# One selective-scan mixer: a one-column product moved to another PSUM bank, an output sum split in two, and the order of work at the turn of each half

## The chip, the core and the metric

The kernel runs on one core of one Trainium2 chip. The metric is the time of one execution on the device in microseconds (us), lower is better. The core has TensorE (PE in the profile's rows, PEld its weight loads), VectorE (DVE), ScalarE (ACT), GpSimd (POOL) and SyncE (SP, which here issues the transfers). Each engine works its own instructions in order; they wait for each other on counting semaphores.

## The reference, cut to what matters

Two transformer layers over 2 x 512 tokens of width 512: attention, a linear layer, then the mixer that the change touches, then a small mixture of experts; a layer norm follows each.

```python
x = L0_attn_x                                             # (2, 512, 512)
x = layernorm(x + L0_attn(x)); x = layernorm(x + L0_ffn(x))
# mixer: 128 heads of 64 channels, state 128, 8 groups of 1024 channels
proj = x @ in_proj_w.T                                    # gate | x, B, C | dt
xBC  = silu(causal depthwise conv(xBC, 4 taps) + conv_b)
y    = ssd(x, A, B, C, D, dt)                             # chunked scan
g    = y * silu(gate)
gg   = g.reshape(b, l, 8, 1024)
g    = gg * rsqrt(mean(gg * gg, -1) + eps) * norm_w       # one norm per group
x    = layernorm(x + g @ out_w.T)
x    = layernorm(x + experts(x))
```

## The kernel before, in words

The mixer runs over 8 groups; all loops are unrolled. A group is 16 steps: `half, c = divmod(k, 8)`, the half of the group's 16 heads (8 heads, 512 channels) and the chunk of 128 tokens. Chunks 0 to 3 are one sequence, 4 to 7 the other (`CPS` = 4). Steps are numbered 0 to 15 below; step 8 is the first of the second half.

The work of a step, by engine and in its order:

- TensorE: in the first half a transpose and a product for `cb`; `project_gate` (12 products of 128 x 512 into `p_gate`); `p_inter` from the carried `state` (line 1661); one convolution input into `p_mix` (12 products; a second one in steps 0, 12, 13 and 14, for B and C); `project_out` of the step before (12 products into `p_out`); the new state (line 1675); the transposes of the next step's x into `p_flip` (line 1579); the intra-chunk product (line 1686) into `p_intra`; last, `square_sums` of the step before (line 1596), a product with one column that sums the squares of y over the partitions.
- ScalarE: half of the decay exponentials, `high_y` (the high part of y), the other half, silu of the gate, the squares of y, the first tap of the convolution (line 784), its silu when VectorE's three taps are done (line 794), a high part of weights in some steps, `keep_half` (the first half's `p_out` into `half_out`), and last `empty_x`, which copies `p_flip` into `x_tokens` (line 1731) for the next step.
- VectorE: `mean_square` (reads the one-column product), `out_halves`, the arguments of the next decay (line 1898), `y_low_part`, `out_sum`, `p_inter` times its decay and plus the skip, state times its decay (line 2007), in steps 9 and 10 `bc_high_part` (line 818), the three taps (line 806), in some steps a high part of weights (line 814), the state, `make_y` (lines 1945, 1950). In steps 0 and 8 `out_low_part` (line 1880) stands ahead of the taps.
- GpSimd: `x_to_state` (line 2121), `x_dt` (2126), `x_skip` (2099), `inv_rms` (2090) where there is one, the decay product (line 2135), `sum_squares` (2105, 2107), then low parts of weights: in steps 9 and 10 `bc_low_part` (line 830), which waits for `bc_high_part`, in steps 3 to 6 and 11 to 14 those of x and gate. In steps 0, 4, 8 and 12 the decay product and `x_skip` come first.

The norm needs the squares of both halves, so a chunk's output is summed late. The first half's `p_out` is kept in `half_out`. Two steps after a step of the second half `out_halves` adds it into `p_out`, and `out_sum` adds `p_out` times the inverse rms to `acc` and sets `p_out` free. `p_out` has one bank; so have `p_inter` and `p_flip`. The one-column product writes column 0 of `p_inter`; line 1661 therefore waits until `mean_square` has read it.

## Time and profile before

| what | value |
| --- | --- |
| time, median of 3 runs (lowest, highest) | 2163.05 us (2160.77, 2163.59) |
| the profiled execution's own time, its span | 2163.59 us, 2161.9 us |
| TensorE busy, weight loads | 2000.6 us (93%), 1537.9 us (71%) |
| VectorE, ScalarE, GpSimd busy | 1615.7 us (75%), 1410.7 us (65%), 1324.2 us (61%) |
| granted TensorE clock, mean | 0.974 of full speed |
| `p_out` products (line 102) | 1536, 407 ns each |
| VectorE taps of x (line 806) | 384, 746 ns each |
| ScalarE's copy of `x_tokens` (line 1731) | 128, 585 ns each |
| VectorE `out_halves` (line 1926), `acc` (line 1934) | 64 of 690 ns, 64 of 747 ns |
| GpSimd decay product (line 2135) | 128, 2448 ns each |

Times of instructions are counted from the start of the span. Matmuls overlap, so their busy time is read as a share and their starts as the clock of TensorE's progress. A wait in a row stands in brackets with the engine and line that ended it.

### The profile page before, as it was taken

What the parts mean: (1) busy time and instruction counts of PE and PEld (TensorE: products, weight loads), DVE (VectorE), ACT (ScalarE), POOL (GpSimd) and SP (SyncE); (2) the same over time, 40 slices, a digit from 0 to 9 for tenths busy, and PEclk for the clock granted to TensorE, in tenths of its full rate; (3) what the DMA queues carried; (4) which work ended last, traced back from release to release, by engine and by line L of the source; (5) the groups of instructions that cost most, each with busy time, mean ns of one, the idle gap of its engine ahead of it and who ended that gap; (6) DMA issues with size and microseconds to landing.
All of it is one profiled execution on the core that took longest, in us unless ns stands there. A gap on an engine that the chain in (4) does not pass through costs nothing.

```text
span 2161.9 us, 33838 instructions
## 1 busy us (share of the span) xinstructions
PE 2000.6 (93%) x11288; PEld 1537.9 (71%) x11288; DVE 1615.7 (75%) x2927; ACT 1410.7 (65%) x2692; POOL 1324.2 (61%) x1233
## 2 busy tenths in 40 slices
PE   8899996799999998999899999999999999999868
PEld 4666575677777777777777777777777777777655
DVE  5777574577887787787878877787787778777766
ACT  1566524577767777777777768776766777677621
POOL 4455240367757676767576757765876678667651
PEclk9999997899999999999999999999999999999879
DMA  4000010333223323232332222323322323222201
GB/s 166 2 0 0 1 55 20 92 97 110 77 72 104 111 66 99 72 116 74 93 103 84 83 88 94 102 65 96 98 88 79 93 88 102 66 93 83 90 14 40
DMA packets 125707, 166.05 MB, mean 77 GB/s; under 512 B 37777, under 2 KB 88977, under 8 KB 121330
## 3 DMA queue, kind: packets, MB, share of 16 engines
q1 hardware_dynamic: 125554, 164.11, 23.6%
q8 instruction: 84, 1.38, 0.3%
q14 instruction: 69, 0.57, 0.1%
HBM read 159.88 MB, written 4.20 MB: 76 GB/s over the span
## 4 chain that ended last, share of the span: by engine, by line
PE 33%; DVE 23%; POOL 15%; issue 10%; ACT 6%; SPq 0%; DMA 0%; DVEq 0%; POOLq 0%; ACTq 0%
PE p_out L102 10%; DVE conv L806 9%; PE p_gate_intra L102 7%; PE p_mix L102 6%; POOL x_dt L2126 3%; DVE w_out L1880 3%; POOL x_to_state L2121 3%; POOL x_skip L2099 3%; DVE state L2007 3%; PE p_gate_intra L1686 3%; POOL w_gate L2080 2%; PE pM L102 2%; ACT wq_t L1763 1%; DVE x_skip L2005 1%; POOL w_x L825 1%
## 5 line engine op out<-in xcount | busy, mean ns | idle before, releaser
L102 PE MATMUL p_out<-w_out,yT 128*128 128x512 f32 x1536 | 395.2, 407 | 40.6 <-DVE acc L1934 40.5
L102 PEld LDWEIGHTS p_out<-w_out,yT 128*128 128x128 f32 x1536 | 293.7, 193 | 122.6 <-issue 51.6
L2135 POOL TENSOR_TENSOR wq_t<-wq_t,cb 128x1024 f32<-128x1024 f32 x128 | 313.4, 2448 | 98.5 <-ACT wq_t L1763 98.3
L806 DVE SCALAR_TENSOR_TENSOR conv<-p_mix,unit_small,conv 128x511 f32<-128x511 f32 (+2 forms) x384 | 286.4, 746 | 109.7 <-ACT conv L784 100.5
L102 PE MATMUL p_gate_intra<-x_high,w_gate 128*128 128x512 f32 x1024 | 353.9, 407 | 5.8 <-ACT x_and_gate L1772 4.6
L102 PE MATMUL p_mix<-x_high,w_x 128*128 128x512 f32 x1024 | 353.4, 406 | 1.4 <-DVE x_low L1147 1.4
L1763 ACT ACTIVATE wq_t<-wq_t,minus_cum 128x128 f32<-128x128 f32 x1024 | 324.9, 391 | 3.6 <-DVE wq_t L1898 2.2
L794 ACT ACTIVATE x_and_gate<-conv 128x512 f32<-128x512 f32 x128 | 80.8, 631 | 272.4 <-DVE conv L806 272.2
L102 PEld LDWEIGHTS p_gate_intra<-x_high,w_gate 128*128 128x128 f32 x1024 | 194.2, 190 | 46.2 <-issue 5.8
L102 PEld LDWEIGHTS p_mix<-x_high,w_x 128*128 128x128 f32 x1024 | 193.5, 189 | 42.3 <-DVE x_low L1147 1.8
L2121 POOL TENSOR_TENSOR x_to_state<-x_tokens,group_dt_end 128x512 f32<-128x512 f32 x96 | 115.9, 1207 | 171.8 <-ACT x_tokens L1731 171.8
L2126 POOL TENSOR_TENSOR x_dt<-x_tokens,group_dt 128x512 f32<-128x512 f32 x128 | 179.0, 1398 | 45.4 <-PE p_gate_intra L1686 31.5
L1898 DVE TENSOR_TENSOR wq_t<-cum_all,group_logs 128x1024 f32<-128x1024 f32 x128 | 202.2, 1580 | 4.0 <-DMA cum_all<-cum_rows 3.7
L102 PE MATMUL p_mix<-x_low,w_x 128*128 128x512 f32 x512 | 202.2, 395 | 0.0
L102 PE MATMUL p_gate_intra<-x_low,w_gate 128*128 128x512 f32 x512 | 201.0, 393 | 0.0
L825 POOL TENSOR_TENSOR w_x<-w_raw_tiles,w_x 128x512 fp32r<-128x512 f32 x64 | 82.2, 1284 | 127.4 <-DVE w_x L814 127.4
L2099 POOL TENSOR_TENSOR x_skip<-x_and_gate,group_skip 128x512 f32<-128x512 f32 x128 | 153.7, 1201 | 4.0 <-ACT x_and_gate L794 4.0
L1686 PE MATMUL p_gate_intra<-wq_t,x_dt 128*64 128x128 f32 x2048 | 140.9, 280 | 14.3 <-POOL wq_t L2135 14.3
L1763 ACT ACT_TABLE_LOAD x118 | 151.4, 1283 | 2.1
L1772 ACT ACT_TABLE_LOAD x110 | 141.1, 1283 | 1.9
L1686 PEld LDWEIGHTS p_gate_intra<-wq_t,x_dt 128*64 128x64 f32 x2048 | 110.3, 137 | 42.4 <-issue 21.8
L1661 PE MATMUL p_inter_state<-bc_channels,state 128*128 128x128 f32 x768 | 105.3, 281 | 32.6 <-DVE mean_square L1917 19.2
(244 smaller groups left out, 4309.0 us busy)
## 6 DMA issues: line engine op xcount, KB each, us to landing
cum_all<-cum_rows SPq DMA_DIRECT2D x128, 512.0 KB, 3.7
exp_cum<-exp_rows SPq DMA_DIRECT2D x192, 128.0 KB, 3.3
w_staged<-in_w_gate SPq DMA_DIRECT2D x16, 1024.0 KB, 5.4
w_raw_tiles<-in_w_x SPq DMA_DIRECT2D x64, 256.0 KB, 3.0
w_staged<-in_w_out SPq DMA_DIRECT2D x16, 1024.0 KB, 4.9
w_raw_tiles<-in_w_bc SPq DMA_DIRECT2D x16, 256.0 KB, 5.4
x<-in_x SPq DMA_DIRECT2D x1, 2048.0 KB, 18.6
out<-x_and_gate SPq DMA_DIRECT2D x8, 256.0 KB, 2.0
```

Of the source, the lines that this page charges most:

```text
L102: last = pe.matmul(dst, left[a](k), right[b](k), start=k == 0 and n_ == 0, stop=stop and k == tiles - 1 and n_ == 2)
L806: m = dve.scalar_tensor_tensor(self.conv[:, par, back:], self.p_mix[:, bank, 0:SEQ - back], w[:, TAPS - 1 - back:TAPS - back], self.conv[: ...
L825: pool.tensor_tensor(self.wx[:, 1, j], self.raw[:, j % 2], self.wx[:, 0, j].bitcast(F32), ALU.subtract).then_inc(self.x_w_split, 1)
L1661: m = pe.matmul(p_inter[:, j * P:(j + 1) * P], state[:, 2 * j:2 * j + 2].rearrange("p h e -> p (h e)"), BC[:, 1, cols], start=True, stop=True)
L1686: m = pe.matmul(p_intra[a * HEAD_P:(a + 1) * HEAD_P, j * P:(j + 1) * P], xdt[:, h], decay[:, k % 2, h], start=True, stop=True)
L1763: m = act.activation(decay[:, k % 2, h], decay[:, k % 2, h], ACT.Exp, bias=neg[:, c, head:head + 1])
L1772: act.activation(tile_of(SG, phase, j), p_gate.rearrange("p (q t) -> p q t", t=P), ACT.Silu).then_inc(sg_done, 1)
L1898: dve.tensor_tensor(decay[:, k % 2], cumB[:], over(logs[:, 0, c, mine], P), ALU.min).then_inc(arg_done, 1)
L2099: pool.tensor_tensor(xskip[:], chunk_of(X, c // CPS, c % CPS), over(dg[:, half], P), ALU.mult).then_inc(xskip_done, 1)
L2121: pool.tensor_tensor(xs[:], xtok[:], over(dtend[:, c, mine], HEAD_P), ALU.mult).then_inc(xs_done, 1)
L2126: pool.tensor_tensor(xdt[:], xtok[:], over(dtg[:, c, mine], HEAD_P), ALU.mult).then_inc(xdt_done, 1)
L2135: pool.tensor_tensor(decay[:, k % 2], decay[:, k % 2], cb[:, c].unsqueeze(1).to_broadcast([P, UNIT_HEADS, P]), ALU.mult).then_inc(decay_do ...
```

## The change

Four edits, which need one another in part. The one-column product of `square_sums` is written to `p_flip`, not `p_inter`: the wait ahead of line 1661 goes, `square_sums` waits for `flip_out` and `flip_x` for `ms_read`. In steps 0 and 8 TensorE does the convolutions and the flip ahead of `project_out`, and ScalarE's and VectorE's split of the new `w_out` moves behind the silu and the taps. `out_halves` is dropped; `out_sum` adds `p_out` times the inverse rms to `acc`, sets `p_out` free, and then adds `half_out` times the inverse rms to `acc`. `bc_high_part` moves to the end of VectorE's steps 9 and 10; GpSimd's `bc_low_part` stays where it is. The layer norm that follows waits for `both_done`, the second accumulation's semaphore, in place of `out_free`. Left out below is only its declaration.

```diff
@@ -1575,6 +1575,7 @@
                     c = k % CHUNKS
                     src = chunk_of(X, c // CPS, c % CPS)
                     wait(pe, flip_out, step(g, k))
+                    wait(pe, ms_read, step(g, k) - (1 if c % CPS == 0 else 2))
                     for j in range(UT):
                         m = pe.transpose(p_flip[:, j * P:(j + 1) * P], src[:, j], ident[:])
                     m.then_inc(flip_done, 1)
@@ -1588,12 +1589,13 @@
                     split_product(pe, p_out[:], [lambda j, i=i: yT[:, i, j] for i in range(2)],
                                   [lambda j, i=i: wo[:, i, j] for i in range(2)], UT).then_inc(out_done, 1)
 
-                def square_sums(g, k, dst):
+                def square_sums(g, k, flips):
 
                     s = step(g, k)
                     pe.wait_ge(sq_sum, s * 2 + 2)
+                    pe.wait_ge(flip_out, flips)
                     wait(pe, ms_read, s)
-                    pe.matmul(dst[:, 0:1], ysq[:, 0], one[:], start=True, stop=True).then_inc(ms_mm, 1)
+                    pe.matmul(p_flip[:, 0:1], ysq[:, 0], one[:], start=True, stop=True).then_inc(ms_mm, 1)
 
                 def first_flip(g, k, first):
 
@@ -1633,19 +1635,16 @@
                             pe.matmul(p_mix[:, bank, P:2 * P], BC[:, 0, cols], BC[:, 1, cols],
                                       start=True, stop=True).then_inc(mix_done, 1)
                         if c == 0:
+                            project_gate(-3 if first and k == 0 else s)
+                            conv_event(*convs[0])
+                            if first and k == 0:
+                                project_gate(-2)
+                            first_flip(g, k, first)
+                            for i, e in convs[1:]:
+                                conv_event(i, e)
                             if before:
-                                project_gate(s)
                                 project_out(*before)
-                                first_flip(g, k, first)
-                                for i, e in convs:
-                                    conv_event(i, e)
                             else:
-                                project_gate(-3)
-                                conv_event(*convs[0])
-                                project_gate(-2)
-                                first_flip(g, k, first)
-                                for i, e in convs[1:]:
-                                    conv_event(i, e)
                                 project_gate(-1)
                                 project_gate(s)
                         else:
@@ -1656,7 +1655,6 @@
                             if carries(c):
                                 pe.wait_ge(state_done, n_feeds(g, k))
                                 wait(pe, skip_sum, n_carries(g, k))
-                                wait(pe, ms_read, s - 1)
                                 for j in range(UT):
                                     m = pe.matmul(p_inter[:, j * P:(j + 1) * P],
                                                   state[:, 2 * j:2 * j + 2].rearrange("p h e -> p (h e)"),
@@ -1689,17 +1687,15 @@
                         if c == CHUNKS - 1:
                             project_out(*before)
                         if before:
-                            wait(pe, skip_sum, n_carries(g, k + 1))
-                            square_sums(*before, p_inter)
+                            square_sums(*before, s + 2 if (k + 1) % CPS else s + 1)
 
                 groups(pe, group)
-                pe.wait_ge(ms_read, GROUPS * STEPS - 1)
+                pe.wait_ge(skip_sum, n_carries(GROUPS, 0))
                 experts.flip(pe, 0)
                 pe.wait_ge(state_done, n_feeds(GROUPS, 0))
                 experts.flip(pe, 1)
                 project_out(GROUPS - 1, STEPS - 1)
-                pe.wait_ge(flip_out, GROUPS * STEPS)
-                square_sums(GROUPS - 1, STEPS - 1, p_flip)
+                square_sums(GROUPS - 1, STEPS - 1, GROUPS * STEPS)
                 pe.wait_ge(ms_read, GROUPS * STEPS)
                 pe.wait_ge(taps, (TAPS - 1) * LAST_CONV)
                 pe.wait_ge(sg_done, GROUPS * STEPS)
@@ -1807,16 +1803,13 @@
                             else:
                                 silu_gate(-3)
                             empty_x(g, k)
-                            if before:
-                                act.wait_ge(out_done, s)
-                                out_high_part(g * 2 + half, half)
                             for i, e in convs:
                                 first_tap(i, *e)
                             if not before:
                                 silu_gate(-2)
                             channels_of(convs[0][1][0], convs[0][1][2], PLAN.conv_parity(k, convs[0][1][0]), s)
-                            if not before:
-                                out_high_part(g * 2 + half, half)
+                            wait(act, out_done, s)
+                            out_high_part(g * 2 + half, half)
                             if half:
                                 keep_half(*before)
                             for i, (e, _, index) in convs[1:]:
@@ -1908,31 +1901,28 @@
                     dve.tensor_tensor(yT[:, 1].rearrange("p j t -> p (j t)"), p_intra,
                                       yT[:, 0].rearrange("p j t -> p (j t)").bitcast(F32), ALU.subtract).then_inc(y_split, 1)
 
-                def mean_square(g, k, src=p_inter):
+                def mean_square(g, k):
                     half, c = divmod(k, CHUNKS)
                     dve.wait_ge(ms_mm, step(g, k) + 1)
                     if half == 0:
-                        dve.tensor_copy(ssq[:, c:c + 1], src[:, 0:1]).then_inc(ms_read, 1)
+                        dve.tensor_copy(ssq[:, c:c + 1], p_flip[:, 0:1]).then_inc(ms_read, 1)
                         return
-                    dve.tensor_scalar(mean_sq[:, c, 0:1], src[:, 0:1], ssq[:, c:c + 1], 1.0 / GROUP_W,
+                    dve.tensor_scalar(mean_sq[:, c, 0:1], p_flip[:, 0:1], ssq[:, c:c + 1], 1.0 / GROUP_W,
                                       ALU.add, ALU.mult).then_inc(ms_read, 1)
                     dve.wait_ge(ms_read, step(g, k) + 1)
                     dve.tensor_scalar(mean_sq[:, c, 1:2], mean_sq[:, c, 0:1], EPS, None, ALU.add).then_inc(ms_done, 1)
 
-                def out_halves(g, k):
-
-                    c = k % CHUNKS
-                    dve.wait_ge(out_done, step(g, k) + 1)
-                    dve.tensor_tensor(p_out[:], p_out[:], half_out[:, c], ALU.add).then_inc(halves_done, 1)
-
                 def out_sum(g, k):
 
                     c = k % CHUNKS
                     at_ = g * CHUNKS + c
-                    dve.wait_ge(halves_done, at_ + 1)
+                    dve.wait_ge(out_done, step(g, k) + 1)
                     dve.wait_ge(rms_done, at_ + 1)
                     dve.scalar_tensor_tensor(acc[:, c], p_out[:], rms[:, c:c + 1], acc[:, c],
                                              ALU.mult, ALU.add).then_inc(out_free, 1)
+                    dve.wait_ge(out_free, step(g, k) + 1)
+                    dve.scalar_tensor_tensor(acc[:, c], half_out[:, c], rms[:, c:c + 1], acc[:, c],
+                                             ALU.mult, ALU.add).then_inc(both_done, 1)
 
                 def make_y(g, k):
 
@@ -1952,7 +1942,7 @@
                 def ahead_norm(k):
 
                     for i in ahead.NORMED[k]:
-                        dve.wait_ge(out_free, step(GROUPS - 1, CHUNKS + i) + 1)
+                        dve.wait_ge(both_done, (GROUPS - 1) * CHUNKS + i + 1)
                         ahead.moments(dve, i, acc[:, i])
                         if i:
                             ahead.norm(dve, i - 1, acc[:, i - 1], ahead.norm3)
@@ -1971,8 +1961,6 @@
                         older = None if first and k < 2 else (g if k > 1 else g - 1, (k - 2) % STEPS)
                         if older:
                             mean_square(*older)
-                        if older and older[1] >= CHUNKS:
-                            out_halves(*older)
                         if c > 1 and k + 1 < STEPS:
                             arguments(s + 1, k + 1)
                         if half == 0:
@@ -2011,9 +1999,6 @@
                             decay_logs(g + 1)
                             dve.wait_ge(logs_done, g * 4 + 8)
                             arguments(s + 1, 0)
-                        if half and c in (1, 2) and not last:
-                            front.bc_high_part(dve, g * 5 + 6, c - 1)
-
                         def taps_of(events):
                             for i, (e, fill, index) in enumerate(events):
                                 if e[0] != "cb":
@@ -2026,14 +2011,12 @@
                             if last and half:
                                 ahead_norm(k)
                             continue
-                        if c == 0 and not (first and k == 0):
-                            out_low_part(g * 2 + half, half)
                         taps_of(events)
                         if 3 <= c < 3 + UT and not (last and half):
 
                             front.x_high_part(dve, g * 5 + 4 + 3 * half + (c - 3) // 2, c - 3)
-                        if first and k == 0:
-                            out_low_part(0, 0)
+                        if c == 0:
+                            out_low_part(g * 2 + half, half)
                         if feeds(c):
                             nf = n_feeds(g, k)
                             flat = state[:].rearrange("p h e -> p (h e)")
@@ -2048,20 +2031,20 @@
                         make_y(g, k)
                         if last and k >= 2 * CHUNKS - 4:
                             ahead_norm(k)
+                        if half and c in (1, 2) and not last:
+                            front.bc_high_part(dve, g * 5 + 6, c - 1)
 
                 groups(dve, group)
                 y_low_part(GROUPS - 1, STEPS - 1)
                 mean_square(GROUPS - 1, STEPS - 2)
-                out_halves(GROUPS - 1, STEPS - 2)
                 experts.low(dve, 0)
                 out_sum(GROUPS - 1, STEPS - 2)
                 experts.low(dve, 1)
-                mean_square(GROUPS - 1, STEPS - 1, p_flip)
-                out_halves(GROUPS - 1, STEPS - 1)
+                mean_square(GROUPS - 1, STEPS - 1)
                 for i in range(NORMED, CHUNKS):
                     if i == CHUNKS - 1:
                         out_sum(GROUPS - 1, STEPS - 1)
-                    dve.wait_ge(out_free, step(GROUPS - 1, CHUNKS + i) + 1)
+                    dve.wait_ge(both_done, (GROUPS - 1) * CHUNKS + i + 1)
                     ahead.moments(dve, i, acc[:, i])
                     ahead.norm(dve, i - 1, acc[:, i - 1], ahead.norm3)
                 ahead.norm(dve, CHUNKS - 1, acc[:, CHUNKS - 1], ahead.norm3)
```

## Rows read from the trace of the kernel before

**Rows 1.** Waits of TensorE: engine, line waited for: us in total, times, longest us.
```profile
PE p_out L102 <- DVE acc L1934: 40.5, 25, 3.6
PE p_inter_state L1661 <- DVE mean_square L1917: 19.2, 10, 4.4
PE p_gate_intra L1686 <- POOL wq_t L2135: 14.3, 16, 3.7
PE p_inter_state L1661 <- DVE sum_squares L1915: 13.3, 8, 1.7
```

**Rows 2.** Windows, one group long: stretch, length, busy us of each engine, clock, DMA.
```profile
1039.00:1248.00 209.00, 200.03 (x1120) 157.64 (x1120) 166.18 (x250) 153.16 (x289) 146.71 (x119) 1.00 0.28 90
```

**Rows 3.** TensorE in steps 0 and 1 (start us, us, engine, line), and a window there.
```profile
1055.38 1.13 PE L1661 MATMUL p_inter_state<-bc_channels,state 128*128 128x128 f32 x8 [1.14 <-DVE mean_square L1917]
...
1248.36 4.51 PE L102 MATMUL p_out<-w_out,yT 128*128 128x512 f32 x12 [2.94 <-DVE acc L1934]
...
1248.00:1253.00 5.00, 4.64 (x14) 3.59 (x15) 0.21 (x1) 0.00 (x0) 2.78 (x2) 0.66 0.47 157
```

**Rows 4.** Timeline of TensorE, steps 8 and 9.
```profile
1140.23 2.96 PE L102 MATMUL p_out<-w_out,yT 128*128 128x512 f32 x12
...
1148.93 0.35 PE L1596 MATMUL p_inter_state<-one_column,y_squares 128*128 128x1 f32 x2 [0.18 <-issue]
...
1153.82 1.13 PE L1661 MATMUL p_inter_state<-bc_channels,state 128*128 128x128 f32 x8 [1.65 <-DVE sum_squares L1915]
...
1162.79 0.38 PE L1596 MATMUL p_inter_state<-one_column,y_squares 128*128 128x1 f32 x2
```

**Rows 5.** Timeline of ScalarE, step 8.
```profile
1144.15 2.56 ACT L1722 ACTIVATE w_out<-w_staged,unit_small 128x512 fp32r<-128x512 f32 x4
...
1152.71 0.59 ACT L1731 ACTIVATE x_tokens<-p_flip 128x512 f32<-128x512 f32 x1
```

**Rows 6.** Timeline of four engines, steps 12 to 14.
```profile
1200.81 0.38 PE L1596 MATMUL p_inter_state<-one_column,y_squares 128*128 128x1 f32 x2
...
1207.41 2.40 POOL L2135 TENSOR_TENSOR wq_t<-wq_t,cb 128x1024 f32<-128x1024 f32 x1
...
1207.54 0.75 DVE L1934 SCALAR_TENSOR_TENSOR acc<-p_out,inv_rms,acc 128x512 f32<-128x512 f32 x1 [1.91 <-POOL inv_rms L2090]
...
1215.59 0.38 PE L1596 MATMUL p_inter_state<-one_column,y_squares 128*128 128x1 f32 x2
...
1215.90 0.58 ACT L1731 ACTIVATE x_tokens<-p_flip 128x512 f32<-128x512 f32 x1
...
1222.35 0.75 DVE L1934 SCALAR_TENSOR_TENSOR acc<-p_out,inv_rms,acc 128x512 f32<-128x512 f32 x1 [1.91 <-POOL inv_rms L2090]
```

**Rows 7.** Timeline of VectorE, step 8.
```profile
1144.90 4.47 DVE L1880 SCALAR_TENSOR_TENSOR w_out<-w_staged,unit_small,w_out 128x512 fp32r<-128x512 f32 x4 [3.74 <-ACT w_out L1722]
```

**Rows 8.** Timelines of VectorE and GpSimd, steps 9 and 10.
```profile
1160.50 0.95 DVE L818 CAST w_bc<-w_raw_tiles 128x512 fp32r<-128x512 f32 x1
...
1161.72 1.27 POOL L830 TENSOR_TENSOR w_bc<-w_raw_tiles,w_bc 128x512 fp32r<-128x512 f32 x1
1164.96 1.04 POOL L2121 TENSOR_TENSOR x_to_state<-x_tokens,group_dt_end 128x512 f32<-128x512 f32 x1 [1.97 <-ACT x_tokens L1731]
...
1168.95 0.54 POOL L2090 TENSOR_TENSOR inv_rms<-mean_square,neg_half 128x1 f32<-128x1 f32 x1
```

**Rows 9.** By line (ns min/median/max), then timelines of VectorE and GpSimd.
```profile
L1880 DVE SCALAR_TENSOR_TENSOR w_out<-w_staged,unit_small,w_out x64: 741/1026/1531, 416.6 to 1990.1; 128x512 fp32r<-128x512 f32 x64
...
L1934 DVE SCALAR_TENSOR_TENSOR acc<-p_out,inv_rms,acc x64: 735/750/753, 540.5 to 2100.0; 128x512 f32<-128x512 f32 x64
...
1157.62 2.41 POOL L2135 TENSOR_TENSOR wq_t<-wq_t,cb 128x1024 f32<-128x1024 f32 x1 [0.22 <-ACT wq_t L1763]
...
1158.35 2.23 DVE L2007 TENSOR_TENSOR state<-state,group_exps 128x512 f32<-128x512 f32 x1
...
1209.54 0.82 DVE L2007 TENSOR_TENSOR state<-state,group_exps 128x512 f32<-128x512 f32 x1
```

More of the change, by code:

```diff
@@ L1467, in mixer @@
         sq_done, ms_done, rms_done = n.sem("sq_done"), n.sem("ms_done"), n.sem("rms_done")
-        out_done, out_free, halves_done = n.sem("out_done"), n.sem("out_free"), n.sem("halves_done")
+        out_done, out_free, both_done = n.sem("out_done"), n.sem("out_free"), n.sem("both_done")
         experts = Experts(nc, n, d, keep, out, (p_inter_state, p_gate_intra, p_mix, p_flip))
```

## Prediction

> **What bounds the kernel now.** I read the page first: TensorE is busy 93% of the span, the others 61 to 75% (the table of the section on the profile). So the question is what TensorE waits for in the mixer, which is eight groups of sixteen steps and most of the time. The list of waits answers it: 40.5 us before the output projection `p_out`, released by DVE's `acc`; 32.5 us before the inter-chunk product at line 1661, released by the two forms of `mean_square`; 14.3 us before line 1686, released by POOL's decay product [rows 1]. A window that is one group long (209 us) has 200.0 us of TensorE work [rows 2]: some 9 us per group can be won, everything beyond that needs less work. Then the timeline of a group shows where the 9 us lie, and, more important here, how far behind TensorE the other engines run. I number the steps 0 to 15.
>
> At step 0 TensorE stands 2.94 us before `p_out`; there the `p_out` then takes 4.51 us, and the granted clock of the stretch is 0.66, so a part of it runs at the lower level [rows 3], where `p_out` otherwise takes 2.96 us [rows 4]. The stall is in every group, the slow `p_out` in about every other. At step 9 line 1661 waits 1.65 us for DVE [rows 4]; its twin in the first half, step 1, waits 1.14 us [rows 3].
>
> **The change, part by part.**
>
> *The one-column product moves from `p_inter` to `p_flip`.* What goes: the wait of line 1661 for `ms_read`. What comes: the product at the end of step k may not start before ScalarE has copied the next step's `x_tokens` out of `p_flip`, because the flip for step k+1 was issued just ahead of it. In twelve of sixteen steps (not 3, 7, 11, 15) that copy is ScalarE's last act of the step, behind the activation that waits for DVE's three taps. TensorE works in order, so behind the one-column product stand the whole next gate projection and convolution. In the old trace ScalarE's copy ends after TensorE's product starts: step 8 at 1153.30 against 1148.93, step 13 at 1216.48 against 1215.59 [rows 4, 5, 6]. The wait is therefore real, not hidden. It costs once what ScalarE is behind; it costs again in each step where the ring ScalarE, DVE, POOL takes longer than TensorE's own step.
>
> *Step 0 and step 8 in another order.* TensorE now does gate, convolution, flip, (second convolution in step 0), and only then `p_out`. At step 0 this puts a flip and two convolutions, over 6 us of work, ahead of `p_out`, where 2.94 us were waited: the stall goes, and every other group also sheds about 1.5 us of slow clock (4.51 against 2.96). But the old `w_out` may be overwritten only after `p_out`, and ScalarE and DVE now do it after the taps. For step 8: the flip is still at 1143.1 (gate 2.9, convolution 2.9 after 1137.4), `x_tokens` to 1144.2, first tap 0.8, three taps of 0.746 us to 1147.4, the activation 0.5, the four `w_out` scalings 2.5, the copy of the half 0.5, `x_tokens` 0.6: 1151.5 [rows 4, 5]. TensorE is ready for its one-column product at 1148.9 as before, and waits 2.5 us. DVE's four `w_out` parts (4.4 us [rows 7]) now end at 1153.1, the state copy at 1153.8, so line 1661 in step 9 starts at 1154.6 instead of 1153.82: of the 1.65 us removed nothing is left, `state_done` and the late gate projection have taken their place. At the product that ends step 9 TensorE is 1.2 us late (1164.0 against 1162.79; the taps gain 0.9 from the next part).
>
> *`bc_high_part` to the end of steps 9 and 10.* The cast (0.95 us [rows 8]) leaves the way of the taps. But POOL's matching `bc_low_part` keeps its place, at the end of POOL's step, ahead of all of POOL's next step: `x_to_state`, `x_dt`, `x_skip`, `inv_rms`, the decay product. In the old trace POOL does it at 1161.72 and is free at 1163.0, waiting for `x_tokens`. Now it starts after `make_y` and the cast, at 1165.4; with 1.3 us for itself and the old 4.5 us from `x_to_state` (1164.96) to the end of `inv_rms` (1169.49), `inv_rms` lands at 1171.2 and the decay product at 1173.6 [rows 8].
>
> *`out_halves` goes, a second accumulation comes.* Removed: 64 additions into `p_out` of 0.69 us. Added: 64 `scalar_tensor_tensor` on `half_out` and `acc`, both in SBUF. The old trace has no such row, so it has two bounds. Below: 0.74 us, the shortest of line 1880, which also has two SBUF tensors. Above: 2.23 us, what line 2007 (two SBUF tensors, the same width) takes at 1158.35, when POOL's decay product runs from 1157.62 to 1160.03; it ends 0.55 us after POOL's does. Line 1934, with one operand in PSUM, never takes more than 0.753 us [rows 9]. And the place is the bad one: in steps 10, 13 and 14 `acc` waits for `inv_rms`, and POOL's very next instruction is the decay product, 2.40 us (1207.41, while `acc` runs at 1207.54 [rows 6]). So I take the value near the upper bound there: the following DVE work is 2.1 us later (1209.81 + 0.55 less 1208.2, where `acc` ends in effect). `out_halves` stood before `acc`'s wait of 1.91 us, so taking it away returns nothing. These are ring steps: taps, POOL's low parts, `inv_rms`, `acc`, taps, where the old ring takes 14.8 us (1207.54 to 1222.35) and TensorE's step as well (1215.59 less 1200.81) [rows 6]. What the ring gains in length TensorE now pays, through the new wait.
>
> The Trainium skill, SBUF — State Buffer, section "SBUF: two separate sides", says that VectorE and GpSimd share a port pair under an exclusive lock, which a VectorE instruction with two SBUF inputs also needs against a GpSimd instruction that reads SBUF; the one that starts later stands still for the whole instruction. This trace agrees (2.23 us against 0.82 us for the same line, the second begun 0.27 us before POOL's product ends [rows 9]). By that rule the upper value holds wherever the two meet, and the sum would be the upper one below.
>
> *The last group and the end.* Without the `ms_read` wait the experts' first transposes and the last `p_out` start earlier; I put that at 1 us gained. The last group's second half has little convolution and no `bc` part: I put the second accumulations there at +1 us. Together 0.
>
> **The sum, for one group.** Second half, lateness of TensorE: 1.2 us after step 9. Step 10: `acc` at 1171.3 to 1172.0, second one to 1174.2, where `acc` ended at about 1170.3 before (`inv_rms` to 1169.49, then 0.75 [rows 8, 9]); less 0.9 for the cast the taps are 3.0 us late, and so `x_tokens` ends at 1179.7, where TensorE came to its product at about 1175.8: 3.9 us late. Steps 11 and 12: the same accumulation, partly inside DVE's old idle time before the taps: +1.5. Steps 13 and 14: +2.1 each, and +0.9 for the 1216.48 against 1215.59: 10.5 us. The next boundary gives back 2.95 (stall) + 0.75 (clock, mean) + 1.14 + 1.4 (two waits for the decay product of some 0.7 us, which a late TensorE no longer sees; on average they are 14.3 us in 16 [rows 1]), 6.2 together, and takes about 1.4 (the bank of the convolution, freed late by DVE's taps of step 15) and 2.5 (one-column products of steps 0, 1 and 4 to 6). Upper value: 10.5 - 6.2 + 3.9 = +8. With the second accumulation at its lower bound, 1.4 us less at some 3.5 places: +3. I take +7, since two of the places are certain meetings with POOL and the others are not. Seven group-long rounds: +49 us. The profiled execution is 2163.6 us (1.7 outside the span), 0.5 above the median; 2163.05 + 49 gives 2212 us.
>
> **Rivals.**
> - *The second accumulation is cheap, the rest holds* (+3 per group): 2163 + 21 = 2184 us. For it: line 2007 also has a 0.82 us execution right behind `acc` [rows 9]. Against: that one began as POOL's product ended [rows 6]. Chance 0.2.
> - *Faster.* The new wait is paid once in each half, then the ring is shorter than TensorE's step and the removed stalls stay removed. Place: steps 1 to 6, where DVE has one convolution's taps and no `acc` from step 2 on. It decides if the ring is at most TensorE's step in steps 10 to 14 too. Gain 6.2 per group less 1.4 us: 4.8 x 7 + 1 = 35 us, 2128 us; half of it, 2146 us, if the second half gives some back. Against: the ring and TensorE are already equal at 14.8 us [rows 6]. Chance 0.13.
> - *They cancel*, 2163 us. Chance 0.05.
> - *Slower still.* TensorE now stands 2 to 2.5 us in several steps; 2.94 us was enough at 1248 for a stretch at the lower clock, 1.5 us each. Two such in each of seven groups add 21 us: 2233 us. Chance 0.12.
> - *The change does not take the step 0 stall away*: `acc` ends 2.94 us after TensorE came to `p_out`, and over 6 us of work now lie ahead of it [rows 3]; under 0.05 and inside the others.
> - My forecast, 2195 to 2230 us: 0.5.
>
> **How the numbers follow.** Slower by more than 0.2% (4.3 us, about what a measurement of this kernel can tell from no change) is 0.5 + 0.2 + 0.12 = 0.82; within 0.2%: 0.05; faster: 0.13. The range starts at 2158, which leaves the faster rival out, and ends at 2245: the upper value of every term (8 x 7 = 56) with most of the slow clock. The likeliest case alone: 2195 to 2230.
>
> **What would show it.** Right: idle time of TensorE before line 1596, at steps 8, 9, 10, 12, 13 and 14, released by ScalarE's `x_tokens`; no wait for `mean_square` at line 1661; no 2.95 us before `p_out` at step 0; the added DVE instruction with a median far over 0.74 us and ends 0.5 us after POOL's decay product; `inv_rms` in step 10 later. A window of one group of about 216 us with TensorE busy still about 200. Wrong: the added instruction at 0.74 us, or TensorE idle under 9 us per group. The forecast fails most easily on the second half: if DVE reaches the taps in time, nothing of the ring is passed on.

## The result and the profile after

The changed kernel takes 2228.49 us (median of 4 runs, 2226.62 to 2230.07), the kernel before beside it 2163.32 us (4 runs): a ratio of 1.0301, 95% interval 1.0283 to 1.0318, 65 us slower. The profiled execution is 2227.83 us with a span of 2226.1.

The first view is the list of waits of TensorE after (total, times, longest), to be held against [rows 1].

```profile
engine line waited for: us in total, times, longest us
PE p_flip L1598 <- issue: 97.6, 75, 2.8
PE p_out L102 <- DVE acc L1921: 35.9, 12, 9.0
PE pKO L324 <- ACT oT L417: 10.8, 16, 1.9
PE p_gate_intra L1684 <- POOL wq_t L2118: 7.0, 1, 7.0
```

The waits before the inter-chunk product (now line 1659) are gone, and so are 15 of the 16 for the decay product. In their place TensorE stands 75 times before the one-column product, 97.6 us in all. The wait for the decay product that is left, and 22.4 of the 35.9 us before `p_out`, lie in the last group's second half; in the seven rounds before it `p_out` waits some 1.86 us in step 10 of each. "issue" says that the profile has no event for what it waits for; the timeline below has it.

Windows of both kernels show where the time lies: the seven group-long rounds from the first to the last group's start, and what follows (columns: span, busy time of PE, its weight loads, DVE, ACT and POOL with instructions, granted clock, DMA share, GB/s). First before, then after.

```profile
401.10:1874.10 1473.00, 1409.64 (x7856) 1110.70 (x7855) 1158.70 (x1736) 1075.18 (x2032) 1022.07 (x822) 1.00 0.28 90
1874.10:2161.90 287.80, 242.26 (x1278) 186.21 (x1276) 199.05 (x403) 146.70 (x299) 153.01 (x133) 0.93 0.19 63
```

```profile
400.50:1940.40 1539.90, 1428.37 (x7861) 1128.25 (x7860) 1201.80 (x1735) 1082.72 (x2032) 1013.82 (x822) 0.98 0.27 86
1940.40:2226.10 285.70, 236.46 (x1273) 182.73 (x1271) 207.65 (x403) 147.47 (x299) 153.94 (x133) 0.94 0.19 63
```

The seven rounds grow by 66.9 us, 9.6 each; the last group and the end shrink by 2.1. Of the 66.9 us, TensorE's idle time is 48.2 (63.4 to 111.5) and its busy time 18.7, at a mean granted clock of 0.98 and not 1.00: the same products, some of them slower. Over the whole execution the busy time grew by less, 13.0 us (2000.6 to 2013.6), since the last group and the end gave 5.8 back.

Inside one group the ends of ScalarE's `x_tokens` are a good clock for the later engines: each of the 75 products that waited starts about 0.1 us after one. Its starts after:

```profile
1077.99 0.58 ACT L1727 ACTIVATE x_tokens<-p_flip 128x512 f32<-128x512 f32 x1
...
1178.85 0.58 ACT L1727 ACTIVATE x_tokens<-p_flip 128x512 f32<-128x512 f32 x1
1192.15 0.60 ACT L1727 ACTIVATE x_tokens<-p_flip 128x512 f32<-128x512 f32 x1 [0.24 <-PE p_flip L1580]
1208.55 0.58 ACT L1727 ACTIVATE x_tokens<-p_flip 128x512 f32<-128x512 f32 x1
1226.99 0.57 ACT L1727 ACTIVATE x_tokens<-p_flip 128x512 f32<-128x512 f32 x1
1236.30 0.58 ACT L1727 ACTIVATE x_tokens<-p_flip 128x512 f32<-128x512 f32 x1
1253.02 0.58 ACT L1727 ACTIVATE x_tokens<-p_flip 128x512 f32<-128x512 f32 x1
1269.75 0.58 ACT L1727 ACTIVATE x_tokens<-p_flip 128x512 f32<-128x512 f32 x1
...
1296.59 0.57 ACT L1727 ACTIVATE x_tokens<-p_flip 128x512 f32<-128x512 f32 x1
```

These are steps 0, 8 to 14 and the next step 0. Before, the same copies start at 1053.68, 1152.71, 1164.31, 1176.14, 1191.78, 1201.09, 1215.90, 1230.71 and 1264.18. The differences, after less before: steps 1 to 8 +1.8 us; step 9 +1.7; step 10 +4.6; step 11 +2.8; step 12 none; steps 13 and 14 +1.9 each (16.7 against 14.8 us); from there to the next step 0 -6.6. Together +8.1 us: 218.6 against 210.5.

These are differences on ScalarE, which before ran up to 4.4 us behind TensorE. The prediction counts lateness on TensorE itself. There the one-column products of step 0, step 7, step 14 and the next step 0 start at 1050.70, 1137.23, 1230.39 and 1261.24 before, and at 1078.67, 1165.24, 1270.42 and 1297.26 after: steps 1 to 7 take as long as before, steps 8 to 14 take 12.0 us more, the turn (steps 15 and 0) 4.0 less. TensorE is busy 201.2 us of this group, as before (201.6), so all of its loss is idle time: one stretch of this group runs at the lower clock after, as one did before. Other groups have more of them than before.

Now step 8 and step 10 on each engine. TensorE in step 8, then at the start of step 10, at its end, and at the end of step 12:

```profile
1179.52 0.35 PE L1598 MATMUL p_flip<-one_column,y_squares 128*128 128x1 f32 x2 [2.77 <-issue]
...
1201.88 3.04 PE L102 MATMUL p_out<-w_out,yT 128*128 128x512 f32 x12 [1.86 <-DVE acc L1921]
1209.23 0.35 PE L1598 MATMUL p_flip<-one_column,y_squares 128*128 128x1 f32 x2 [2.00 <-issue]
...
1236.97 0.35 PE L1598 MATMUL p_flip<-one_column,y_squares 128*128 128x1 f32 x2 [2.02 <-issue]
```

Each one-column product starts 0.09 to 0.10 us after an `x_tokens` ends (1178.85 + 0.58, 1208.55 + 0.58, 1236.30 + 0.58). VectorE and GpSimd around step 10 (`half_out` is named `attn` in the profile, and `wq_t<-wq_t,cb` on POOL is the decay product):

```profile
1194.59 0.42 DVE L818 CAST w_bc<-w_raw_tiles 128x512 fp32r<-128x512 f32 x1
...
1200.98 0.75 DVE L1921 SCALAR_TENSOR_TENSOR acc<-p_out,inv_rms,acc 128x512 f32<-128x512 f32 x1 [2.91 <-POOL inv_rms L2073]
1201.77 1.99 DVE L1924 SCALAR_TENSOR_TENSOR acc<-attn,inv_rms,acc 128x512 f32<-128x512 f32 x1
...
1205.61 2.31 DVE L806 SCALAR_TENSOR_TENSOR conv<-p_mix,unit_small,conv 128x511 f32<-128x511 f32 x3
```

```profile
1195.09 1.29 POOL L830 TENSOR_TENSOR w_bc<-w_raw_tiles,w_bc 128x512 fp32r<-128x512 f32 x1 [7.34 <-DVE w_bc L818]
1196.34 2.03 POOL L2104 TENSOR_TENSOR x_to_state<-x_tokens,group_dt_end 128x512 f32<-128x512 f32 x1
...
1200.34 0.54 POOL L2073 TENSOR_TENSOR inv_rms<-mean_square,neg_half 128x1 f32<-128x1 f32 x1
1200.85 2.36 POOL L2118 TENSOR_TENSOR wq_t<-wq_t,cb 128x1024 f32<-128x1024 f32 x1
```

Read them as one chain: GpSimd idles 7.34 us for the late cast (of which only the part from 1192.75, when `x_tokens` is there, holds anything up), does `bc_low_part` (1.29), only then `x_to_state` and, at 1200.34, `inv_rms`; `acc` waits 2.91 us for it; the second accumulation starts beside the decay product and ends at 1203.76, 0.55 us after that one (1203.21); the taps end at 1207.92, the silu and `x_tokens` follow, and TensorE's one-column product is the last link.

### The profile page after: what moved, and what is told of

Same layout as the page of the kernel before. It is cut to its first block, busy times and chain, and to the rows that moved or that the text cites. A ratio compares the mean times of both kernels' runs of the same rounds, so it can differ in the third digit from the quotient of the medians.

```text
span 2226.1 us, 33932 instructions
## 1 busy us (share of the span) xinstructions
PE 2013.6 (90%) x11288; PEld 1551.8 (70%) x11288; DVE 1667.5 (75%) x2927; ACT 1419.0 (64%) x2692; POOL 1316.8 (59%) x1233
## 4 chain that ended last, share of the span: by engine, by line
PE 59%; issue 11%; POOL 8%; DVE 6%; ACT 4%; SPq 0%; DMA 0%; POOLq 0%; DVEq 0%; ACTq 0%
PE p_mix L102 16%; PE p_gate_intra L102 13%; PE p_out L102 12%; PE p_gate_intra L1684 5%; PE p_inter_state L1673 3%; PE p_inter_state L1659 3%; PE p_flip L1580 2%; DVE conv L806 2%; PE pM L102 2%; POOL wq_t L2118 1%; POOL x_to_state L2104 1%; PE p_flip L1598 1%; POOL x_skip L2082 1%; ACT w_out L1718 1%; POOL x_dt L2109 1%
## 5 line engine op out<-in xcount | busy, mean ns | idle before, releaser
L102 PE MATMUL p_out<-w_out,yT 128*128 128x512 f32 x1536 | 389.5, 403 | 35.9 <-DVE acc L1921 35.9
L102 PE MATMUL p_gate_intra<-x_high,w_gate 128*128 128x512 f32 x1024 | 371.2, 425 | 5.6 <-ACT x_and_gate L1768 4.5
L102 PEld LDWEIGHTS p_gate_intra<-x_high,w_gate 128*128 128x128 f32 x1024 | 204.7, 200 | 49.3 <-issue 5.7
L1891 DVE TENSOR_TENSOR wq_t<-cum_all,group_logs 128x1024 f32<-128x1024 f32 x128 | 211.5, 1652 | 3.9 <-DMA cum_all<-cum_rows 3.7
L102 PE MATMUL p_gate_intra<-x_low,w_gate 128*128 128x512 f32 x512 | 210.6, 411 | 0.0
L2104 POOL TENSOR_TENSOR x_to_state<-x_tokens,group_dt_end 128x512 f32<-128x512 f32 x96 | 128.6, 1340 | 125.3 <-ACT x_tokens L1727 125.3
L2109 POOL TENSOR_TENSOR x_dt<-x_tokens,group_dt 128x512 f32<-128x512 f32 x128 | 156.9, 1226 | 37.5 <-PE p_gate_intra L1684 33.2
L2082 POOL TENSOR_TENSOR x_skip<-x_and_gate,group_skip 128x512 f32<-128x512 f32 x128 | 160.9, 1257 | 4.0 <-ACT x_and_gate L794 4.0
L784 ACT ACTIVATE conv<-p_mix,unit_small 128x512 f32<-128x512 f32 x128 | 99.6, 778 | 87.0 <-PE p_mix L102 86.8
L1924 DVE SCALAR_TENSOR_TENSOR acc<-attn,inv_rms,acc 128x512 f32<-128x512 f32 x64 | 138.0, 2156 | 2.3
```

What stands on the lines that cost most here:

```text
L102: last = pe.matmul(dst, left[a](k), right[b](k), start=k == 0 and n_ == 0, stop=stop and k == tiles - 1 and n_ == 2)
L784: act.activation(self.conv[:, par], self.p_mix[:, bank], ACT.Identity, bias=w[:, TAPS:TAPS + 1], scale=w[:, TAPS - 1:TAPS]).then_inc(self. ...
L1891: dve.tensor_tensor(decay[:, k % 2], cumB[:], over(logs[:, 0, c, mine], P), ALU.min).then_inc(arg_done, 1)
L1924: dve.scalar_tensor_tensor(acc[:, c], half_out[:, c], rms[:, c:c + 1], acc[:, c], ALU.mult, ALU.add).then_inc(both_done, 1)
L2082: pool.tensor_tensor(xskip[:], chunk_of(X, c // CPS, c % CPS), over(dg[:, half], P), ALU.mult).then_inc(xskip_done, 1)
L2104: pool.tensor_tensor(xs[:], xtok[:], over(dtend[:, c, mine], HEAD_P), ALU.mult).then_inc(xs_done, 1)
```

## The experiments

Twelve kernels, in three sets of four; the kernel before ran beside each set at 2166.6, 2162.7 and 2161.7 us. Ratios are to it; a difference between runs of two sets is that of their ratios times 2163 us.

| run | what it is | us | ratio (95%) |
| --- | --- | --- | --- |
| e1 | product alone | 2223.0 | 1.0266 (1.0247 to 1.0285) |
| e2 | order alone | 2106.8 | 0.9723 (0.9707 to 0.9740) |
| e3 | second accumulation alone | 2224.1 | 1.0260 (1.0243 to 1.0277) |
| e4 | late cast alone | 2181.5 | 1.0069 (1.0053 to 1.0086) |
| e5 | as e3, operand in PSUM | 2195.9 | 1.0150 (1.0128 to 1.0173) |
| e6 | all four, `x_tokens` first | 2231.3 | 1.0318 (1.0301 to 1.0336) |
| e7 | product and order | 2142.1 | 0.9900 (0.9867 to 0.9933) |
| e8 | order, earlier mean square | 2103.1 | 0.9726 (0.9710 to 0.9742) |
| e9 | as e3, behind the taps | 2179.7 | 1.0084 (1.0062 to 1.0105) |
| e10 | all but the second accumulation | 2166.4 | 1.0026 (1.0005 to 1.0047) |
| e11 | all but the product | 2198.4 | 1.0172 (1.0149 to 1.0194) |
| e12 | all four, sum behind the taps | 2181.4 | 1.0090 (1.0067 to 1.0112) |

**The four parts alone (e1 to e4).** Each is one part of the diff of the change, nothing else. Of each, the lines that carry it:

```diff
# e1
-                    pe.matmul(dst[:, 0:1], ysq[:, 0], one[:], start=True, stop=True).then_inc(ms_mm, 1)
+                    pe.matmul(p_flip[:, 0:1], ysq[:, 0], one[:], start=True, stop=True).then_inc(ms_mm, 1)
...
# e2
+                            for i, e in convs[1:]:
+                                conv_event(i, e)
                             if before:
                                 project_out(*before)
...
# e3
-                    dve.tensor_tensor(p_out[:], p_out[:], half_out[:, c], ALU.add).then_inc(halves_done, 1)
+                    dve.scalar_tensor_tensor(acc[:, c], half_out[:, c], rms[:, c:c + 1], acc[:, c],
+                                             ALU.mult, ALU.add).then_inc(both_done, 1)
...
# e4
-                            front.bc_high_part(dve, g * 5 + 6, c - 1)
...
                         if last and k >= 2 * CHUNKS - 4:
                             ahead_norm(k)
+                        if half and c in (1, 2) and not last:
+                            front.bc_high_part(dve, g * 5 + 6, c - 1)
```

e1: 

> Only the one-column product moved to p_flip, everything else as before. Theory A (the new wait for x_tokens passes on what the ring of VectorE and GpSimd is late, and costs little itself): some 3 us per group, 2180 us, with idle time before the one-column product of 20 to 40 us in all. Rival B (the new wait is the whole loss): 2220 us or more. Rival C (the new wait is hidden once the removed wait at line 1661 is counted): 2163 us or less.

e2: 

> Only the new order of steps 0 and 8. Theory A: the 2.95 us before p_out at step 0 go, with the slow p_out of every other group, and nothing of size comes: 2150 us (2140 to 2158). Rival D (ScalarE's and VectorE's later split of w_out makes step 1 and 9 late by as much): 2163 us within 4.

e3: 

> Only the second accumulation in place of out_halves. Theory A (the added instruction stands behind GpSimd's decay product, 2.1 us later each time in the steps where VectorE has no slack): 2185 to 2200 us, its mean near 2.1 us; half of that if VectorE's lateness does not reach TensorE without the new wait. Rival E (it is as cheap as the one it replaces): 2163 us, mean near 0.75 us.

e4: 

> Only bc_high_part at the end of steps 9 and 10. Theory A (GpSimd's bc_low_part, still ahead of its next step, is late and with it inv_rms, acc and p_out): +2 us per group, 2175 us. Rival F (the cast out of the way of the taps is a gain and GpSimd has the slack): 2158 to 2163 us.

Measured, against 2166.6: +56, -60, +57, +15 us. The sum is +68, the whole change +65: the parts nearly add. Of the theories that I held, only e4's met what was measured. e1 landed in its rival B (the new wait is the whole loss, 2220 us or more), e2 and e3 outside both of theirs. The one-column product costs over three times the 17 us that I had put, the second accumulation about twice its 22 to 37, and the order gives 60 us where I expected 13. TensorE's waits in e2:

```profile
PE p_inter_state L1658 <- DVE sum_squares L1909: 13.4, 8, 1.7
PE p_inter_state L1658 <- DVE mean_square L1911: 11.4, 3, 4.4
PE p_gate_intra L1683 <- POOL wq_t L2127: 10.8, 16, 3.3
PE pKO L324 <- ACT oT L417: 10.8, 16, 1.9
PE p_out L102 <- DVE acc L1928: 10.4, 4, 3.7
```

In e1, ScalarE and then TensorE at the end of a step 0:

```profile
1064.13 0.63 ACT L794 ACTIVATE x_and_gate<-conv 128x512 f32<-128x512 f32 x1 [1.71 <-DVE conv L806]
1066.30 0.63 ACT L794 ACTIVATE bc_channels<-conv 128x512 f32<-128x512 f32 x1 [1.53 <-DVE conv L806]
1066.84 0.58 ACT L1730 ACTIVATE x_tokens<-p_flip 128x512 f32<-128x512 f32 x1
```

```profile
1067.51 0.35 PE L1598 MATMUL p_flip<-one_column,y_squares 128*128 128x1 f32 x2 [3.58 <-issue]
```

There the convolutions stand last in TensorE's step, ScalarE has to wait for the taps of both before it comes to `x_tokens`, and the one-column product, 3.58 us late, has every product of the next step behind it. In step 8 of the same group it is 4.66 us. The waits before the one-column product are 80.1 us in all, against the 32.5 us that went before line 1661 [rows 1]. The clock adds to it: the profiled executions differ by 39 us in TensorE's idle time and by 14 us in its busy time (2000.6 to 2014.9), and e1's granted clock is 0.955 to 0.964 in its runs, where the kernel before has 0.971 to 0.975.

In e2 the wait before `p_out` fell from 40.5 us in 25 places [rows 1] to 10.4 in 4. A group in e2 takes 202.1 us (`x_tokens` of step 0 at 1032.12 and 1234.25) of the 210.5 before, with TensorE busy 199: nearly all of the 9 us that [rows 2] leave. Over the whole execution TensorE's idle time fell by 43 us and its busy time by 13 (2000.6 to 1987.3).

**Is it the operand or the place? (e5, e9)** e5 reads `p_out` (PSUM) a second time, so it leaves `half_out` out of the sum; e9 is e3 with the same instruction behind the taps. Both are shown against e3, cut to the instruction itself.

```diff
# e5
-                    dve.scalar_tensor_tensor(acc[:, c], half_out[:, c], rms[:, c:c + 1], acc[:, c],
-                                             ALU.mult, ALU.add).then_inc(both_done, 1)
+                    dve.scalar_tensor_tensor(acc[:, c], p_out[:], rms[:, c:c + 1], acc[:, c],
+                                             ALU.mult, ALU.add).then_inc(out_free, 1)
# e9
                         taps_of(events)
+                        if older and older[1] >= CHUNKS:
+                            half_sum(*older)
```

e5: 

> The kernel before, with the second accumulation alone as in the run e3, but its first operand is read from p_out (PSUM) a second time and not from half_out (SBUF), and p_out is set free after it. The output leaves the first half's projection out and counts the second's twice; the number and the sizes of VectorE's instructions are those of e3. Theory A (what costs is that two SBUF operands make VectorE stand while GpSimd's decay product runs): every second accumulation takes about 0.75 us, as line 1934 does, and the time is 2160 to 2172 us. Rival B (an additional dependent instruction behind inv_rms costs, whatever its operands): the time is that of e3 within 10 us, 2214 to 2234 us. Between: 2185 to 2200 us if both hold in part.

e9: 

> The kernel before with the second accumulation alone, as e3 (which took 57 us more), but placed behind the three taps and not directly behind the first accumulation; its operands, its size and its number are those of e3. Theory A (what costs is that it stands ahead of the taps, beside GpSimd's decay product): it takes near 0.75 us in most steps, the taps start where they did before, and the time is 2160 to 2180 us. Rival B (it costs wherever it stands, since VectorE's whole step is the ring): 2200 to 2225 us. Rival C (it meets GpSimd's other work behind the taps instead): a mean still over 1.5 us and 2180 to 2200 us.

The added line in e3, then in e5, then in e9 (shortest, median and longest, in ns):

```profile
L1931 DVE SCALAR_TENSOR_TENSOR acc<-attn,inv_rms,acc x64: 752/2038/2780, 543.7 to 2164.2; 128x512 f32<-128x512 f32 x64
```

```profile
L1931 DVE SCALAR_TENSOR_TENSOR acc<-p_out,inv_rms,acc x64: 750/751/754, 543.4 to 2131.8; 128x512 f32<-128x512 f32 x64
```

```profile
L1935 DVE SCALAR_TENSOR_TENSOR acc<-attn,inv_rms,acc x64: 739/742/2768, 546.1 to 2113.8; 128x512 f32<-128x512 f32 x64
```

Operand and place each take the median from 2.04 to 0.75 us: it is the meeting of the two, SBUF operands and GpSimd's decay product. In the changed kernel 62 of the 64 second accumulations end 0.54 to 0.56 us after a decay product does. In time, e9 comes out on theory A, at +18 where e3 has +56 by the ratios: the place is 38 of them. e5 lies between the theories at +33: with every sum at 0.75 us a link of that length behind `inv_rms` still costs, though a part of the 33 is e5's own, since its `p_out` comes free later (58.1 us of waits there, 46.8 in e3). By e5 the standing still beside GpSimd is then worth some 23 of e3's 56 us or more. What the last 18 us of e9 are is not shown.

**Does the first new wait cause the loss? (e6)** ScalarE copies `x_tokens` before its share of `w_out`:

```diff
+                            if before:
+                                empty_x(g, k + 1)
                             wait(act, out_done, s)
                             out_high_part(g * 2 + half, half)
...
```

> The changed kernel, but in steps 0 and 8 ScalarE copies x_tokens of the next step ahead of its share of the new w_out. Theory A (TensorE's 2.77 us and 1.39 us before the one-column product of steps 8 and 0 come from ScalarE's order alone, and the gate products after them run at a lower clock because of that stall): both waits go, the mean granted clock rises, the gate products fall from 425 ns towards 407 ns, and the time is 2190 to 2205 us. Rival B (TensorE catches up with the ring in the next steps whatever the order): the waits go and others of the same length come in steps 9 to 14, 2220 to 2232 us.

2231.3 us, no gain. The waits of e6, and one in step 9 and one in step 10 of the same group:

```profile
PE p_flip L1598 <- issue: 81.3, 68, 2.2
PE p_out L102 <- DVE acc L1923: 34.5, 18, 9.0
PE p_inter_state L1659 <- DVE state L2032: 22.1, 15, 1.7
```

```profile
1182.13 1.16 PE L1659 MATMUL p_inter_state<-bc_channels,state 128*128 128x128 f32 x8 [1.66 <-DVE state L2032]
...
1207.29 0.35 PE L1598 MATMUL p_flip<-one_column,y_squares 128*128 128x1 f32 x2 [2.00 <-issue]
```

The 2.77 us of step 8 are gone and the gate products fell from 425 to 421 ns; TensorE now waits 1.66 us for the state in step 9, and step 10 has its 2.00 us as before. The wait of step 0 is gone too, and the one of step 1 is 2.17 us and not 1.09. The rival is right: the ring of VectorE, ScalarE and GpSimd sets the second half, and taking away the stall ahead of it gained nothing in all.

**Pairs and leaving one out (e7, e10, e11, e12).** e7 is e1 and e2 together. e10 is the change with `out_halves` kept and no second accumulation, e11 the change with the one-column product in `p_inter`, e12 the change with e9's place for the second accumulation.

e7: 

> The kernel before with two of the four parts, the one-column product in p_flip and the new order of steps 0 and 8 (out_halves and the cast stay as they were). Theory A (each part costs what it costs alone, +56 and -60): 2155 to 2168 us. Rival B (in the new order TensorE comes to the one-column product later against ScalarE, so the product's wait costs less than alone): 2125 to 2145 us. Rival C (the new order moves ScalarE's copy of x_tokens behind the w_out scalings, so it costs more): 2175 us and above.

e10: 

> The changed kernel with out_halves kept and no second accumulation: the one-column product, the new order and the late cast stay. e7 (product and order) took 2142 us. Theory A (the second accumulation is the largest single cost, and the late cast costs 15 us as it does alone): 2150 to 2162 us. Rival B (the cast's lateness is hidden once TensorE has slack at the turn, as it has in the new order): 2138 to 2148 us. Rival C (the parts do not add; the second accumulation costs little where TensorE already waits at the one-column product): above 2190 us.

e11: 

> The changed kernel with the one-column product left in p_inter: the second accumulation, the new order and the late cast stay. Theory A (the parts add as they cost alone, -60 + 57 + 15): 2170 to 2180 us. Rival B (the wait before the one-column product only shows the length of the ring that the second accumulation sets, so the same time is lost before line 1661 or p_out instead): 2205 to 2230 us. On the other side: 2140 to 2160 us, if the order's gain covers the second accumulation too.

e12: 

> The changed kernel whole, with the second accumulation moved behind the taps. Theory A (its place is what costs): the added instruction's mean falls well under 2.16 us, acc's wait stays, and the time is 2165 to 2190 us, of which the product's move and the cast explain what is over e2. Rival B (TensorE still waits for x_tokens because of the one-column product, whatever the sum does): 2205 to 2228 us.

e7, at 2142, lies inside rival B: in the new order the product costs 38 us (e7 less e2), in the old one 56. Its waits before the one-column product are 49.7 us in e7 and 80.1 in e1, 46 times in both: as often, but shorter. e10 falls outside all three guesses, and its ten runs spread from 2158 us, at a granted clock of 0.977, to 2176, at 0.967. By it the second accumulation is worth 59 us in the whole change, and the late cast 27 behind e7, where it has 15 alone; the intervals of the three ratios leave some 8 us of doubt on the 27 and 4 on the 15. e11 came between its theories: the product is worth 28 us there. e12 is theory A: the place of the second accumulation alone is worth 46 of the 65 us. In the order in which they were put together: -60 (order), +38 (product), +27 (cast), +59 (second accumulation), +64 in all.

**The best version (e8).** e2 with `mean_square` read earlier:

```diff
-                        if older:
+                        if older and c != 1 and not (last and k > 2 * CHUNKS - 4):
                             mean_square(*older)
...
+                        if c == 0 and not (first and k == 0):
+                            mean_square(*before)
                         make_y(g, k)
...
```

> The kernel before with the new order of steps 0 and 8 alone (e2, 2107 us), and in addition mean_square of the step before is read ahead of make_y in steps 0 and 8, and in the last three steps of the last group ahead of the layer norm. Theory A (of the waits left in e2, 13.4 and 11.4 us before line 1661, step 1's and 9's 1.67 us in each group and the three of the end are VectorE's place for mean_square): they go, 2085 to 2097 us. Rival B (state_done or the skip holds the same product a little later): 2100 to 2107 us. On the other side: make_y is 0.2 us later and delays sum_squares, 2110 us and above.

2103.1 us, ratio 0.9726 where e2 has 0.9723: no difference that can be measured. The 13.4 us of e2 before the inter-chunk product became 2.2 us and the 11.4 became 4.5, but `p_out` waits 22.0 and not 10.4, and the decay product 16.7 and not 10.8. The waits moved. The new order alone is the version to keep; it beats the kernel before by 2.8%.

## Why the prediction was right, and which term was mis-sized

The direction, the main mechanism and the range (2158 to 2245) held; 2228.5 lies 16 us over the 2212 and at the edge of the likeliest case's own 2195 to 2230. That the total came so near owes something to luck: against what I expected of the parts alone, the order gave 47 us more and the product took 39 us more, which nearly cancel. Step by step:

- **The new wait.** Named before line 1596 (now 1598) at steps 8, 9, 10, 12, 13 and 14 for `x_tokens`: in the group read above it came at 8, 10, 12, 13 and 14, and step 9 has none. The 2.5 us of step 8 are 2.77. That the waits for `mean_square` and the stall of step 0 before `p_out` [rows 3] go was right too.
- **Step 9.** The text let the state hold line 1661. In the trace after nothing waits there: the 2.77 us and the lower clock that follows bring TensorE later, and VectorE is earlier than I had it, its `w_out` parts 0.75 us each and not 1.03 [rows 9]. e6 takes the first away, and the wait for the state appears: the cause was there, but behind another.
- **The late cast.** Right in kind: `inv_rms` of step 10 waits for `bc_low_part`. Under-priced: `x_to_state` starts 3.6 us after `x_tokens` ends and not 0.07 [rows 8], since the cast is behind a `make_y` that is itself late; 1.7 us was put for `inv_rms`, and the late cast costs 15 us alone and 27 behind product and order. It also makes a wait that the text did not name, the 1.86 us before `p_out` in step 10, where there were some 0.6 before.
- **The second accumulation.** I took 2.1 us between 0.74 and 2.23; the mean of 64 is 2.156 us. The trace agrees with the Trainium skill, SBUF — State Buffer, section "SBUF: two separate sides", on the exclusive lock that a VectorE instruction with two SBUF inputs needs against GpSimd: 2.04 us beside the decay product, 0.75 with one operand in PSUM. What was wrong was to count two places as certain and the rest as doubtful. `inv_rms` releases `acc`, and the decay product is GpSimd's next instruction: 62 of the 64 met it, and the median is near the upper value.
- **The sum (the mis-sized term).** I took +7 for a group, from bounds of +3 and +8, seven times, and 0 for the last group and the end. Measured: +9.6 and -2.1. In the group read above, TensorE is 12.0 us late over steps 8 to 14 (10.5 put), and the turn and the first half give 4.0 back (6.2 less 3.9, so 2.3, put): +8.0, the upper value. Over all seven rounds the +9.6 are 6.9 us of idle time and 2.7 us of busy time. The mis-sized term is the clock: the sum has it as 0.75 us given back per group, and it took 2.7. The lower clock after the new stalls, 18.7 us of busy time in seven rounds, stood outside the sum as the rival "slower still", with 21 us. Forecast and rival both came, in part.
- **The gain inside.** I put 6.2 us less 1.4 per group for the turn, with the removed waits at line 1661 in it; the order alone gives 8.4 (210.5 to 202.1). I had weighed it only together with what takes it back.
- **The product's move** stood in my sum as +2.5 and a part of the +3.9 of step 10; alone it costs 56 us, which I expected to be 17. In the old order the wait before it reaches 4.7 us; for step 0 the rows of e1 show why.

What stays open: how much of e5's 33 us is the later `p_out` and how much the longer ring, what e9's 18 us are, and whether and why the late cast costs more behind e7 than alone.

## What to carry to other kernels

A product that borrows the free column of a bank inherits every later reader of that bank: before moving it, look up who empties the new bank and how far behind that engine runs. An accumulation with two SBUF operands directly behind a value that GpSimd has just released meets GpSimd's next instruction nearly always (62 of 64 here); behind the taps, which read PSUM, the same instruction took 0.74 us. Where several edits are made at once, price each alone: here one gave 60 us and the other three took back 124.

## What the runs showed of the hardware

The line of VectorE's `w_out` parts, whose minimum, median and maximum were 741, 1026 and 1531 ns before [rows 9], and the cast of `bc_high_part` after (418, 948 and 961 ns before):

```profile
L1873 DVE SCALAR_TENSOR_TENSOR w_out<-w_staged,unit_small,w_out x64: 741/747/752, 416.0 to 2053.3; 128x512 fp32r<-128x512 f32 x64
L818 DVE CAST w_bc<-w_raw_tiles x16: 415/418/421, 298.7 to 1865.9; 128x512 fp32r<-128x512 f32 x16
```

In the group read above both stand where GpSimd idles now (1175.6 to 1179.5 and 1187.8 to 1195.1), and in all groups they take the shortest times they had. A cast with one SBUF input more than halves as well, which I had not looked for.

After TensorE's 2.77 us at step 8 the granted clock of the next 7 us is 0.76, so some half of it is at the lower of the two levels, 1.2 and not 2.4 GHz:

```profile
1180.00:1187.00 7.00, 7.00 (x29) 5.68 (x29) 4.83 (x8) 6.03 (x13) 6.67 (x6) 0.76 0.23 75
```

Not every stall does this. In the seven rounds the 4.5 us behind a wait of 2.77 us have a mean granted clock of 0.62 to 0.65 six times and of 1.00 once; behind the waits of 1.87 to 2.05 us before the one-column product it is 0.62 to 0.68 nine times and 1.00 ten times, and behind the 1.86 us before `p_out` 0.67 once and 1.00 six times. That makes 16 such stretches, where the kernel before has three in its seven rounds, behind its stalls of 2.9 to 3.3 us before `p_out`. The 13 more, at about 1.5 us each (4.51 against 2.96 [rows 3, 4]), are an estimate of 20 us, near the 18.7 measured. The gate products, which come directly behind the one-column product, are at 425 ns on average, 407 before.
